# A two-layer transformer block on eight cores: layer 0's queries and keys projected transposed and placed by SBUF transfers, in one block with the attention

## The chip, the cores and the metric

The kernel runs on the eight cores of one Trainium2 chip. Every core computes all of layer 0 for all 1024 tokens; only in layer 1 does each core keep its own 128 rows. The cores exchange nothing. The metric is the device time of the slowest core in microseconds.

## The reference

What matters here is the attention of layer 0, on layer-normed tokens (1 x 1024 x 256, 16 heads of 16 dimensions):

```python
xn = _layernorm(x, axis=-1)
Q, K, V = (proj(Wq, bq), proj(Wk, bk), proj(Wv, bv))     # [b, 16, 1024, 16]
Q = _apply_rope(Q, cos, sin)      # pairs of even and odd dimensions are rotated
K = _apply_rope(K, cos, sin)
scores = jnp.einsum('bhqd,bhkd->bhqk', Q, K) * (1.0 / math.sqrt(D_K))
scores = jnp.where(causal[None, None], scores, -jnp.inf)
probs = jax.nn.softmax(scores, axis=-1)
att = jnp.einsum('bhqk,bhkd->bhqd', probs, V)
```

A quantised feed-forward gates it, and a second layer with 16 heads of 128 and a mixture of experts follows; the change doesn't touch them.

## The kernel before

Numbers are kept as a sum of a high part (rounded to TensorE's faster float32 form) and a low part, and a product takes three matmuls (hi hi, hi lo, lo hi): three_pass, L81.

norm_project0 is one block. SP issues all loads (L165) in the order x (four pairs of tiles), w0, identity, biases, rotary tables and the rest. DVE takes the statistics of all eight token tiles, one chain of six tiny operations turns them into scales (ACT's square root is L362), DVE normalises (L259), PE transposes (L176), ACT and DVE make the high and low parts (L368, L265). Then a loop over the eight token tiles of 128 tokens: PE projects queries and keys of a tile with the tokens in the partitions (six matmuls of 512 columns), DVE adds the bias (L294) and forms the cosine and the two sine products (L308, L309, L311), POOL adds them (L353), ACT makes two copies of the high part (L388), POOL the low part (L345), PE transposes the 16 blocks of 128x128 (to_rows, L209), and DVE and ACT evict them into the row layout qz and kz (L317, L380), three tiles later in PE's order (LAG). Values are projected at the end of the loop and stay in PSUM.

qz and kz are the operands of the scores. A pair of heads takes 128 partitions, 64 for each; of the 64 rows 48 hold high and low parts of 16 dimensions (queries: hi, hi, lo; keys: hi, lo, hi), and the last 16 rows hold two parts of the negated row maximum on the query side against ones on the key side, so that one matmul gives score minus maximum.

attention0 is a second block. It runs through eight phases (four heads, one half of the queries; the first half needs keys of the first half alone, the second half all keys) in 160 steps. In step n PE makes a piece of scores for the maxima (pieces, L513 to L521) and DVE reduces it (L654); the same PE loop makes the scores of step n - 39 (scores, L535 to L543), which ACT turns into exponentials (L609). So 39 steps have maxima only, and steps 160 to 198 have exponentials only. Three steps after the end of a phase PE transposes its maxima (POOL splits them, L637 and L640; ACT copies them, L616) and SP sends them into qz by two small transfers (L488). Six steps behind the exponentials PE multiplies by the values (L563). All PSUM banks stand in one ring of seven, in the order of the jobs:

```python
    LAG = 39
    LAG_PV = LAG + 6
    NB, NV, RING = 7, 4, 3
    M_STEP = [FIRST[p] + COUNT[p] + 3 for p in range(NP)]
```

Each engine runs its own instructions strictly in the order in which the code gives them; semaphores tie the engines.

Of the kernel before, what the change touches and what calls it, by code (L numbers as in the profile page):

```python
# [86 lines left out]
def project_values(pe, out, t, xn_hi, xn_lo, wv):  # L87

    cut = slice(t * P, t * P + P)
    three_pass(pe, out, [(xn_hi[:, k, cut], xn_lo[:, k, cut], wv["wv_hi"][:, k, :], wv["wv_lo"][:, k, :])  # L90
                         for k in range(NK)], stop=False)
    pe.matmul(out, wv["ident_r"][:, :], wv["bv_hi"][:, :], start=False, stop=False)
    return pe.matmul(out, wv["ident_r"][:, :], wv["bv_lo"][:, :], start=False, stop=True)


def norm_project0(nc, w, x0, xn_tok, xn_hi, xn_lo, ident, zero, qz, kz, vz, wv, v_raw):
# [5 lines left out]

    QK = 2 * H0 * DH0

    PAIR = 2
    PAIRS = NT // PAIR

    PROJ = 4
    LAG = PROJ - 1
    PER_BANK = NT // PROJ  # L110

    BY_DVE = 1
    with Scope(nc) as s:
        stats = s.sb("n0_stats", [P, NT, 6], F32)
        mv = s.sb("n0_mv", [P, NT, 2], F32)
        ln = s.sb("n0_ln", [P, 6, NT], F32)
        qk = s.sb("p0_qk", [P, 2, QK], F32)

        spare = xn_tok.rearrange("p t d -> p (t d)")
        t1 = spare[:, 0:2 * QK].rearrange("p (n c) -> p n c", n=2)  # L120
        rot = spare[:, 2 * QK:4 * QK].rearrange("p (n c) -> p n c", n=2)
        t2 = s.sb("p0_t2", [P, 2, QK], F32)
        zq = s.sb("p0_zq", [P, 2, H0, 4, DH0], F32R)
        zk = s.sb("p0_zk", [P, 2, H0, 4, DH0], F32R)
        proj = [v_raw[i // 2][:, i % 2 * QK:i % 2 * QK + QK] for i in range(PROJ)]

        tp = [s.ps(f"p0_tp{i}", [P, HALF]) for i in range(4)]
        stats_done, aggr_done, small_done = s.sem("n0_stats_done"), s.sem("n0_aggr_done"), s.sem("n0_small_done")
        sd_done, norm_done = s.sem("n0_sd_done"), s.sem("n0_norm_done")
        xT_ready, hi_done, lo_done = s.sem("n0_xT_ready"), s.sem("n0_hi_done"), s.sem("n0_lo_done")  # L130
        w_hi_done = s.sem("n0_w_hi_done")
        w_lo_done = {e: s.sem(f"n0_w_lo_{e}") for e in ("pool", "dve")}
        ones_done, zero_done = s.sem("n0_ones_done"), s.sem("n0_zero_done")
        masks_done = s.sem("n0_masks_done")
        proj_ready, qk_done, terms_done = s.sem("p0_proj_ready"), s.sem("p0_qk_done"), s.sem("p0_terms_done")
        rot_done, z_hi_done = s.sem("p0_rot_done"), s.sem("p0_z_hi_done")
        z_lo_done = s.sem("p0_z_lo_done")
        tp_ready, tp_act, tp_dve = s.sem("p0_tp_ready"), s.sem("p0_tp_act"), s.sem("p0_tp_dve")
        spare_done = s.sem("p0_spare_done")
        tok = lambda t: slice(t * P, t * P + P)  # L140

        def pairs(z):
            return z.rearrange("p h r d -> p (h r d)").rearrange("p (a c) -> p a c", c=P)

        def rotated(t, a, n):
            return rot[:, t % 2, a * D:a * D + D].rearrange("p (h d) -> p h d", h=H0)\
                .unsqueeze(2).broadcast_to([P, H0, n, DH0])

        def rows_to(b, t):

            at = slice(4 * (b % 2), 4 * (b % 2) + 4)
            return qz[:, t * P // HALF, at, t * P % HALF:t * P % HALF + P] if b < 2 else kz[:, at, tok(t)]

        def halves(t, a):

            z = (zq, zk)[a][:, t % 2]
            return (z[:, :, 0:2, :], z[:, :, 2:3, :]) if a == 0 else (z[:, :, 0:3:2, :], z[:, :, 1:2, :])

        with nc.Block() as block:  # L159

            @block.sync
            def _(sp):
                for sem, group in w["loads"]:
                    for out, src in group:
                        sp.dma_start(out, src).then_inc(sem, 16)  # L165
                for sem, group in w["loads"]:
                    sp.wait_ge(sem, 16 * len(group))

            @block.tensor
            def _(pe):  # L170
                def norm_transposed(b):
                    for t in range(PAIR * b, PAIR * b + PAIR):
                        pe.wait_ge(norm_done, t + 1)
                        for k in range(NK):
                            at = k * PAIR * P + t % PAIR * P
                            last = pe.transpose(tp[b][:, at:at + P], xn_tok[:, t, k * P:k * P + P], ident[:, :])  # L176
                    last.then_inc(xT_ready, 1)

                def project(t):
                    if t == 0:  # L180

                        pe.wait_ge(w_lo_done["pool"], 1)
                        pe.wait_ge(w_lo_done["dve"], 1)
                    if t >= PROJ:

                        pe.wait_ge(qk_done, t - PROJ + 1)

# [1541 lines left out]
```

## Time and profile before

| | us |
|---|---|
| median of three runs | 416.72 |
| lowest and highest | 414.88, 418.44 |
| profiled execution, its own time | 415.75 |
| its span on the slowest core (core 7) | 414.2 |
| spans of the other cores | 411.8 to 413.9 |

The span goes from the first to the last instruction of one core. Busy shares over the whole span are PE 86%, DVE 59%, ACT 46%, POOL 18%; they are means over stages of different kinds, so the stages are read one by one. A busy matmul may be waiting inside a pipeline. "PEclk" is the granted share of TensorE's clock (1.00 is 2.4 GHz, 0.50 is 1.2 GHz). Idle time is put down to what ended it.

### The profile page before, as it was taken

What the parts mean: (1) busy time and instruction counts of PE and PEld (TensorE: products, weight loads), DVE (VectorE), ACT (ScalarE), POOL (GpSimd) and SP (SyncE); (2) the same over time, 40 slices, a digit from 0 to 9 for tenths busy, and PEclk for the clock granted to TensorE, in tenths of its full rate; (3) what the DMA queues carried; (4) which work ended last, traced back from release to release, by engine and by line L of the source; (5) the groups of instructions that cost most, each with busy time, mean ns of one, the idle gap of its engine ahead of it and who ended that gap; (6) DMA issues with size and microseconds to landing.
All of it is one profiled execution on the core that took longest, in us unless ns stands there. A gap on an engine that the chain in (4) does not pass through costs nothing. (4 is left out here: it accounts for less than half of the span.)

```text
span 414.2 us, 7977 instructions; the slowest of 8 cores (411.8 to 414.2 us)
## 1 busy us (share of the span) xinstructions
PE 357.1 (86%) x2478; PEld 254.3 (61%) x2478; DVE 243.8 (59%) x476; ACT 191.7 (46%) x375; POOL 72.7 (18%) x108
## 2 busy tenths in 40 slices
PE   0286898899999999998869699998699999799996
PEld 0175797575466465553548588887588557356764
DVE  2789836986877878660006873658735432576540
ACT  0435564035766766768733333354233522454430
POOL 2267860000000000010000620203223113000000
PEclk9998998558999999999977989999979999999999
DMA  6800000000000000000009996000000000500000
GB/s 135 212 6 0 3 2 0 4 2 2 4 2 3 4 2 4 2 3 3 2 15 293 334 339 217 1 2 1 1 2 0 2 0 2 203 0 2 1 2 13
DMA packets 6296, 18.88 MB, mean 46 GB/s; under 512 B 1264, under 2 KB 3568, under 8 KB 5488
## 3 DMA queue, kind: packets, MB, share of 16 engines
q1 hardware_dynamic: 6256, 18.37, 14.6%
q8 instruction: 22, 0.36, 0.4%
q14 instruction: 18, 0.15, 0.1%
HBM read 18.11 MB, written 0.13 MB: 44 GB/s over the span
## 5 line engine op out<-in xcount | busy, mean ns | idle before, releaser
L654 DVE TENSOR_REDUCE a_part<-v_raw 128x4 f32<-128x512 f32 (+1 forms) x94 | 56.4, 633 | 10.2 <-PE v_raw L521 6.5
L609 ACT ACTIVATE a_prob<-v_raw 128x512 f32<-128x512 f32 (+1 forms) x89 | 46.2, 549 | 30.5 <-PE v_raw L543 22.3
L609 ACT ACTIVATE a_prob<-a_ring 128x512 f32<-128x512 f32 (+1 forms) x71 | 38.6, 569 | 21.6 <-PE a_ring L543 17.2
L654 DVE TENSOR_REDUCE a_part<-a_ring 128x4 f32<-128x512 f32 (+1 forms) x66 | 39.8, 628 | 13.4 <-PE a_ring L521 13.0
L513 PE MATMUL v_raw<-kz,qz 64*128 64x512 f32 (+3 forms) x113 | 44.1, 466 | 1.0 <-ACT vz L598 1.0
L563 PE MATMUL a_O<-a_prob,vz 128*32 128x512 f32 (+3 forms) x384 | 40.1, 505 | 3.8 <-ACT a_prob L609 3.7
L535 PE MATMUL v_raw<-qz,kz 64*128 64x512 f32 (+3 forms) x103 | 39.1, 431 | 1.4 <-DVE a_part L654 1.3
L535 PE MATMUL a_ring<-qz,kz 64*128 64x512 f32 (+3 forms) x89 | 32.1, 424 | 0.2 <-DVE a_part L654 0.2
L513 PE MATMUL a_ring<-kz,qz 64*128 64x512 f32 (+3 forms) x79 | 31.8, 468 | 0.3 <-PEq L159 0.3
L513 PEld LDWEIGHTS v_raw<-kz,qz 64*128 64x128 f32 x113 | 22.2, 215 | 16.2 <-issue 15.4
L1477 DVE TENSOR_REDUCE a_neg_max<-a_S 128x1 f32<-128x256 f32 (+3 forms) x16 | 13.2, 824 | 19.5 <-PE a_S L1379 19.5
L535 PEld LDWEIGHTS v_raw<-qz,kz 64*128 64x128 f32 x103 | 18.6, 193 | 8.1 <-issue 7.2
L1377 PE MATMUL a_S<-kT,qT 128*128 128x512 f32 (+1 forms) x48 | 20.1, 528 | 3.7 <-ACT a_prob L1452 2.7
L1452 ACT ACTIVATE a_prob<-a_S,a_neg_max 128x256 f32<-128x256 f32 (+3 forms) x16 | 12.7, 796 | 22.1 <-DVE a_neg_max L1477 22.0
L1095 POOL TENSOR_TENSOR b_rot<-b_t 128x512 f32<-128x512 f32 x12 | 15.3, 1276 | 42.2 <-DVE b_t L1200 40.2
L637 POOL CAST a_neg_parts<-a_neg 128x8 fp32r<-128x8 f32 x16 | 2.6, 190 | 114.2 <-DVE a_neg L664 114.2
L513 PEld LDWEIGHTS a_ring<-kz,qz 64*128 64x128 f32 x79 | 16.5, 217 | 9.2 <-issue 8.6
L1411 PE MATMUL a_O<-a_pT,first 128*128 128x512 f32 (+3 forms) x64 | 20.0, 436 | 0.7 <-DVE a_pT L1492 0.7
L176 PE MATMUL p_tp<-ident,second 128*128 128x128 f32 x16 | 4.3, 424 | 18.3 <-DVE second L259 18.3
L535 PEld LDWEIGHTS a_ring<-qz,kz 64*128 64x128 f32 x89 | 15.7, 191 | 5.9 <-issue 5.8
L81 PE MATMUL m_bank<-xn_hi,f_w_hi 128*128 128x512 f32 x48 | 19.1, 397 | 0.0
L81 PE MATMUL m_bank<-xn_lo,f_w_hi 128*128 128x512 f32 x48 | 19.0, 397 | 0.0
(230 smaller groups left out, 947.8 us busy)
## 6 DMA issues: line engine op xcount, KB each, us to landing
wf<-in_wf SPq DMA_DIRECT2D x6, 384.0 KB, 6.8
wq<-in_wq SPq DMA_DIRECT2D x1, 2048.0 KB, 29.8
a_wo<-in_wo SPq DMA_DIRECT2D x1, 2048.0 KB, 8.7
wd<-in_wd SPq DMA_DIRECT2D x1, 1792.0 KB, 25.7
wg<-in_wg SPq DMA_DIRECT2D x1, 1760.0 KB, 16.8
wu<-in_wu SPq DMA_DIRECT2D x1, 1760.0 KB, 21.4
first<-in_x_tok SPq DMA_DIRECT2D x4, 256.0 KB, 6.1
x_tok<-in_wkv SPq DMA_DIRECT2D x1, 1024.0 KB, 12.3
```

What stands on the lines that cost most here:

```text
L81: last = pe.matmul(out, a, b, start=start and n == 0, stop=stop and n == 3 * len(terms) - 1, skip_group_check=not check)
L176: last = pe.transpose(tp[b][:, at:at + P], xn_tok[:, t, k * P:k * P + P], ident[:, :])
L513: last = pe.matmul(bank[:, at:at + w], qz[rows, i // QBLOCKS, pair, i % QBLOCKS * P:i % QBLOCKS * P + P], kz[rows, pair, k:k + w], start=T ...
L535: last = pe.matmul(bank[:, at:at + w], kz[rows, pair, j * P:j * P + P], qz[rows, q // HALF, pair, q % HALF:q % HALF + w], start=True, stop ...
L563: last = pe.matmul(O[32 * hh:32 * hh + 32, q - c * HALF:q - c * HALF + w], vz[:, j, HG * g + hh, :], prob[:, quad % RING, hh, at:at + w], ...
L609: act.activation(prob[:, n // HG % RING, hh, 0:w], bank_of(("E", n))[:, 0:w], ACT.Exp).then_inc(exp_done, 1)
L654: dve.tensor_reduce(part[:, c, g % 2, by_side(hh), slot:slot + w // P], bank_of(("S", step))[:, 0:w].rearrange("p (b x) -> p b x", x=P), AX.X,
L1095: pool.tensor_tensor(rot[:, r % 2, :], t1[:, r % 2, :], t2[:, r % 2, :], ALU.add).then_inc(rot_done, 1)
L1377: pe.matmul(S[u % 2][:, at:to], qT[:, g, a, :, :].rearrange("p h i -> p (h i)"), kT[:, g, at:to], start=True, stop=to != n)
L1411: last = pe.matmul(O[:, a * P:QB * P], v[:, j, g * DH1:g * DH1 + DH1], pT[g % 2][:, j, a:QB, :].rearrange("p a c -> p (a c)"), start=j == ...
L1452: act.activation(prob[:, u % RP, 0:n], S[u % 2][:, 0:n], ACT.Exp, bias=neg_max[:, u:u + 1], accum_out=sums[:, u:u + 1]).then_inc(exp_done, 1)
L1477: dve.tensor_reduce(neg_max[:, u:u + 1], S[u % 2][:, 0:length(u)], AX.X, ALU.max, negate=True)\
```

## The change

One block, attention0, now does all of this. Tokens are taken in two halves of 512. The weights' columns are permuted (even dimensions, then odd, ordered by pair of heads), and the projection is made with dimensions in the partitions and 512 tokens in the columns: for each of the four units of PROJ (keys of the first half, queries of the first half, keys of the second, queries of the second) two groups of six matmuls, one of even dimensions and one of odd. The rotary tables are spread and transposed on the chip once (four ACT operations, sixteen transposes, four copies). DVE makes two products per group straight from PSUM, adding the bias as a per-partition scalar, and rotates the even half; POOL rotates the odd half. ACT makes the high part and POOL the low part, and 12 transfers per unit, each of 64 rows of 512 tokens (128 KB) to eight partitions by eight pairs of heads, put them in qz and kz. SP issues eight of them and ACT four. qz and half of kz are cleared by POOL, the other half of kz by DVE, ones are placed by two transfers. The phases' order is changed so that the two first need the first token half alone; the last unit is projected within steps 4 and 10, and four of the eight value tiles within steps 17 to 35. The scale of the scores moves into the exponential. Loads come in another order. The core of the diff (the removed block norm_project0 stands above in full):

```diff
-def norm_project0(nc, w, x0, xn_tok, xn_hi, xn_lo, ident, zero, qz, kz, vz, wv, v_raw):
...
-def attention0(nc, qz, kz, vz, v_raw, ident, diag_ident, diag_mask, diag_mask_t, att):
-    PHASES = ((0, 0), (0, 1), (1, 0), (1, 1), (2, 0), (2, 1), (3, 1), (3, 0))
+def attention0(nc, w, x0, xn_tok, xn_hi, xn_lo, ident, zero, qz, kz, vz, wv, diag_ident, diag_mask, diag_mask_t, att):
+    PROJ = ((1, 0), (0, 0), (1, 1), (0, 1))
+    PLACES = (((0, 0), (DH0, 0), (3 * DH0, 1)), ((0, 0), (DH0, 1), (3 * DH0, 0)))
+    PHASES = ((0, 0), (1, 0), (0, 1), (1, 1), (2, 0), (2, 1), (3, 1), (3, 0))
...
+    BEFORE = [("B", n) for n in range(2 * NC)] + [("X", 0), ("X", 1)] + [("J", j) for j in range(4)] + \
+             [("V", t) for t in range(TH)] + [("X", 2), ("X", 3), ("J", 4), ("J", 5)]
+    J_STEP = {6: 4, 7: 10}
+    V_STEP = {TH + n: 17 + 6 * n for n in range(NT - TH)}
...
+        def place(queue, u, odd, side, n):
+            kind, c = PROJ[u]
+            for row, part in PLACES[kind]:
+                if part == n:
+                    row += 64 * side + DH0 // 2 * odd
+                    to = slice(row, row + DH0 // 2)
+                    queue.dma_start(f32(qz[to, c, :, :] if kind == 0 else kz[to, :, half(c)]),
+                                    f32(split[64 * side:64 * side + 64, u % 2, odd, n, :])).then_inc(placed[u], 16)
...
             @block.sync
+                for u in range(len(PROJ)):
+                    for odd in range(2):
+                        sp.wait_ge(r_hi_done, 2 * u + odd + 1)
+                        place(sp, u, odd, 0, 0)
+                        sp.wait_ge(r_lo_done, 2 * u + odd + 1)
+                        for side in range(2):
+                            place(sp, u, odd, side, 1)
                 for p, (g, c) in enumerate(PHASES):
                     sp.wait_ge(m_done, p + 1)
...
             @block.tensor
+                def project(j):
+                    kind, c = PROJ[j // 2]
+                    bank = bank_free(("J", j))
...
+                    cols = slice(kind * D + j % 2 * P, kind * D + j % 2 * P + P)
+                    three_pass(pe, bank[:, :], [(w["w0_hi"][:, k, cols], w["w0_lo"][:, k, cols],
+                                                 xn_hi[:, k, half(c)], xn_lo[:, k, half(c)]) for k in range(NK)])\
+                        .then_inc(proj_ready, 1)
...
                 def pieces(n):
+                    if n == FIRST[p]:
+                        g, c = PHASES[p]
...
+                        for k in (2 * c, 2 * c + 1):
+                            pe.wait_ge(placed[k], 16 * 12)
...
             @block.scalar
+                def rotated_hi(u):
+                    for odd in range(2):
+                        act.wait_ge(rot_done[odd], u + 1)
+                        if u >= 2:
+                            act.wait_ge(placed[u - 2], 16 * 12)
+                        act.activation(split[:, u % 2, odd, 0, :], rot[:, u % 2, odd, :], ACT.Copy).then_inc(r_hi_done, 1)
+                    for odd in range(2):
+                        act.wait_ge(r_hi_done, 2 * u + odd + 1)
+                        place(act, u, odd, 1, 0)
...
+                for n in range(2 * NC):
+                    table_out(n)
+                deviation(0)
+                norm_hi(0)
+                norm_hi(1)
+                deviation(1)
...
+                rotated_hi(0)
+                value_out(0)
+                value_out(1)
+                rotated_hi(1)
+                value_out(2)
+                value_out(3)
+                norm_hi(2)
+                norm_hi(3)
...
+                rotated_hi(2)
                 for step in range(STEPS):
+                    if step == J_STEP[7] + 4:
+                        rotated_hi(3)
...
             @block.gpsimd
+                def rotated(u):
+                    pool.wait_ge(terms_done, 8 * (u // 2) + 4 * (u % 2) + 4)
+                    pool.tensor_tensor(rot[:, u % 2, 1, :], terms[:, u % 2, 2, :], terms[:, u % 2, 3, :], ALU.add)\
+                        .then_inc(rot_done[1], 1)
+                    for odd in range(2):
+                        pool.wait_ge(r_hi_done, 2 * u + odd + 1)
+                        pool.tensor_tensor(split[:, u % 2, odd, 1, :], rot[:, u % 2, odd, :], f32(split[:, u % 2, odd, 0, :]),
+                                           ALU.subtract).then_inc(r_lo_done, 1)
...
+                for t in range(TH, NT):
+                    normed(t)
+                rotated(0)
+                pool.wait_ge(*w["diag_loaded"])
+                for to, src in w["casts"]:
+                    pool.tensor_copy(to, src).then_inc(masks_done, 1)
+                rotated(1)
+                rotated(2)
+                rotated(3)
+                pool.memset(vz[:, :, :, DH0:2 * DH0], 1.0).then_inc(vz_set, 1)
+                negated(0)
...
             @block.vector
+                def rope(j):
+                    u, odd = j // 2, j % 2
...
+                    for n, table in ((odd, odd), (2 + odd, 1 - odd)):
+                        dve.scalar_tensor_tensor(terms[:, u % 2, n, :], bank_of(("J", j))[:, :], bias, tab[:, table, half(c)],
+                                                 ALU.add, ALU.mult).then_inc(terms_done, 1)
+                    if odd:
+                        dve.wait_ge(terms_done, 4 * u + 3)
+                        dve.tensor_tensor(rot[:, u % 2, 0, :], terms[:, u % 2, 0, :], terms[:, u % 2, 1, :], ALU.subtract)\
+                           .then_inc(rot_done[0], 1)
...
+                for j in range(4):
+                    rope(j)
+                norm_lo(2)
+                norm_lo(3)
+                rope(4)
+                rope(5)
                 for step in range(STEPS):
...
+                    for j in J_STEP:
+                        if J_STEP[j] + 2 == step:
+                            rope(j)
...
-            norm_project0(nc, w, x0, xn_tok, xn_hi, xn_lo, ident, zero, qz, kz, vz, wv, v_raw)
-            attention0(nc, qz, kz, vz, v_raw, ident, diag_ident, diag_mask, diag_mask_t, att)
+            w |= {"loads": x_half[0] + [(rope_loaded, rope), (w0_loaded, [(w["w0"], a["w0"][:, :, 0:2 * D])])] + x_half[1] +
+                           [(wv_loaded, values), (diag_loaded, diag), (rest_loaded, rest)],
...
+            attention0(nc, w, x0, xn_tok, xn_hi, xn_lo, ident, zero, qz, kz, vz, wv, diag_ident, diag_mask, diag_mask_t, att)
```

## Rows read from the trace of the kernel before

**Rows 1.** Busy time by stage; start:end, length, busy (instructions) of each engine, clock, DMA.

```profile
0.00:21.20 21.20, 2.90 (x12) 2.09 (x13) 10.22 (x32) 4.16 (x6) 5.49 (x11) 1.00 0.74 171
21.20:66.00 44.80, 37.78 (x246) 33.36 (x244) 30.36 (x45) 24.05 (x46) 29.84 (x40) 0.96 0.01 2
66.00:87.60 21.60, 18.98 (x118) 14.11 (x118) 20.64 (x39) 3.62 (x6) 1.21 (x5) 0.59 0.01 2
...
97.00:186.00 89.00, 85.74 (x923) 49.22 (x921) 69.62 (x130) 60.62 (x127) 3.83 (x23) 1.00 0.01 3
```

**Rows 2.** Groups by line up to 66 us; count, busy us, mean ns, idle before.

```profile
L353 POOL TENSOR_TENSOR second<-second,p_t 128x256 f32<-128x256 f32 x16 | 13.9, 885 | 2.2 <-DVE p_t L311 2.2
L209 PE MATMUL p_tp<-ident,p_zk 128*128 128x128 f32 x64 | 8.9, 286 | 0.0
L380 ACT ACTIVATE kz<-p_tp 128x512 fp32r<-128x512 f32 x16 | 8.8, 601 | 0.3 <-PE p_tp L209 0.3
...
L308 DVE TENSOR_TENSOR second<-p_qk,rope_c 128x512 f32<-128x512 f32 x8 | 7.5, 943 | 1.2 <-DVE p_qk L294 0.9 <-POOL second L353 0.2
...
L294 DVE TENSOR_TENSOR p_qk<-v_raw,bias 128x512 f32<-128x512 f32 x8 | 5.4, 681 | 2.0 <-PE v_raw L81 2.0
L388 ACT ACTIVATE p_zq<-second 128x512 fp32r<-128x512 f32 x8 | 5.1, 638 | 4.1 <-POOL second L353 4.1
```

**Rows 3.** Timeline, DVE: the bias addition of two successive token tiles; start us, us.

```profile
46.19 0.68 DVE L294 TENSOR_TENSOR p_qk<-v_raw,bias 128x512 f32<-128x512 f32 x1
...
50.59 0.67 DVE L294 TENSOR_TENSOR p_qk<-v_raw,bias 128x512 f32<-128x512 f32 x1
```

**Rows 4.** Busy time in a window of the loads; the last two are DMA share and GB/s.

```profile
11.00:13.00 2.00, 0.00 (x0) 0.00 (x0) 0.87 (x10) 0.94 (x1) 0.00 (x0) 1.00 0.99 343
```

**Rows 5.** Timeline of the head: statistics, square root, projection matmuls.

```profile
5.39 1.49 DVE L270 BATCH_NORM_STATS2 n_stats<-first 128x6 f32<-128x256 f32 x4 [5.39 <-DMA first<-in_x_tok]
...
9.69 1.46 DVE L270 BATCH_NORM_STATS2 n_stats<-first 128x6 f32<-128x256 f32 x4 [2.81 <-DMA first<-in_x_tok]
...
13.35 0.21 ACT L362 ACTIVATE n_ln<-n_ln 128x8 f32<-128x8 f32 x1
...
21.21 0.77 PE L81 MATMUL v_raw<-w_hi,xn_hi 128*128 128x512 f32 x1
...
22.21 0.63 PE L81 MATMUL v_raw<-w_hi,xn_lo 128*128 128x512 f32 x1
...
22.64 0.63 PE L81 MATMUL v_raw<-w_hi,xn_hi 128*128 128x512 f32 x1
...
25.51 0.39 PE L81 MATMUL v_raw<-w_hi,xn_lo 128*128 128x512 f32 x1
...
25.74 0.40 PE L81 MATMUL v_raw<-w_hi,xn_hi 128*128 128x512 f32 x1
```

**Rows 6.** Groups by line, POOL: the fill of vz and a subtraction of 512 columns.

```profile
L322 POOL MEMSET vz<- 128x2048 f32 x1 | 1.8, 1804 | 0.0
...
L328 POOL TENSOR_TENSOR w_lo<-first,w_hi 128x512 fp32r<-128x512 f32 x1 | 1.3, 1262 | 10.8 <-ACT w_hi L364 10.8
```

**Rows 7.** Maxima to qz: SP's two issues; GB/s in 40 slices of 92.5 to 95.0; one window.

```profile
92.68 1.26 SPq L488 DMA_DIRECT2D qz<-a_m_rows  x2
...
GB/s 0 0 262 0 0 0 0 0 0 0 0 0 0 0 0 0 0 0 0 0 0 0 0 33 33 33 33 0 0 0 0 0 0 8 33 25 41 25 0 0
...
93.90:94.20 0.30, 0.30 (x7) 0.29 (x5) 0.23 (x1) 0.16 (x1) 0.00 (x0) 0.50 0.10 27
```

**Rows 8.** First maxima, first exponential; windows: maxima on DVE alone, then all engines.

```profile
66.72 1.89 DVE L654 TENSOR_REDUCE a_part<-a_ring 128x4 f32<-128x512 f32 x3 [3.40 <-PE a_ring L521]
...
87.62 0.60 ACT L609 ACTIVATE a_prob<-v_raw 128x512 f32<-128x512 f32 x1 [12.09 <-PE v_raw L543]
...
66.70:80.20 13.50, 13.04 (x24) 0.61 0.01 3
...
70.00:87.60 17.60, 16.02 (x91) 11.84 (x89) 17.46 (x35) 0.27 (x1) 0.69 (x4) 0.50 0.01 2
```

More of the change, by code:

```diff
@@ L492, in _ @@
                     sp.wait_ge(m_placed[n], 16 * NP)
+                for sem, group in w["loads"]:
+                    sp.wait_ge(sem, 16 * len(group))
             @block.tensor
@@ new lines, in values @@
+                def values(t):
+                    bank = bank_free(("V", t))
+                    if t == 0:
+                        pe.wait_ge(wv_lo_done, 2)
+                        pe.wait_ge(w_hi_done, 2 * NK + 3)
+                    out = bank[:, 0:D]
+                    three_pass(pe, out, [(xn_hi[:, k, tok(t)], xn_lo[:, k, tok(t)], wv["wv_hi"][:, k, :], wv["wv_lo"][:, k, :])
+                                         for k in range(NK)], stop=False)
+                    pe.matmul(out, wv["ident_r"][:, :], wv["bv_hi"][:, :], start=False, stop=False)
+                    pe.matmul(out, wv["ident_r"][:, :], wv["bv_lo"][:, :], start=False, stop=True).then_inc(v_ready, 1)
@@ L581, in heads_transposed @@
                     last.then_inc(t_ready, 1)
+                pe.wait_ge(*w["ident_loaded"])
+                for kind, n in BEFORE:
+                    {"B": table_transposed, "X": norm_transposed, "J": project, "V": values}[kind](n)
                 for step in range(STEPS):
@@ new lines, in _ @@
+                for n, table in enumerate((w["rope_c"][:, :, 1, 0::2], w["rope_s"][:, :, 1, 1::2])):
+                    for side in range(2):
+                        act.activation(tab_tok[:, n, :, 64 * side:64 * side + 64].rearrange("p t (j a) -> p t j a", a=H0 // 2),
+                                       table.unsqueeze(3).broadcast_to([P, NT, DH0 // 2, H0 // 2]), ACT.Copy).then_inc(tab_set, 1)
+                act.wait_ge(*w["w0_loaded"])
+                for k in range(NK):
+                    for kind in range(2):
+                        cut = slice(kind * D, kind * D + D)
+                        act.activation(by_pair(w["w0_hi"][:, k, cut]), by_dim(w["w0"][:, k, cut]), ACT.Copy).then_inc(w_hi_done, 1)
@@ new lines, in rope @@
+                def rope(j):
+                    u, odd = j // 2, j % 2
+                    kind, c = PROJ[u]
+                    if j == 0:
+                        dve.wait_ge(tab_done, 2 * NC)
+                        dve.wait_ge(*w["bias_loaded"])
+                    dve.wait_ge(proj_ready, j + 1)
+                    if u >= 2 and not odd:
+                        dve.wait_ge(r_lo_done, 2 * u - 2)
+                    bias = w["bias"][:, kind, odd:odd + 1]
+                    for n, table in ((odd, odd), (2 + odd, 1 - odd)):
[5 more added lines that the diff above has]
+                           .then_inc(rot_done[0], 1)
@@ new lines, in _ @@
+                for n in range(1, 6):
+                    small(0, n)
+                for t in range(TH):
+                    normed(t)
+                norm_stats(1)
+                small(1, 0)
+                norm_lo(0)
+                small(1, 1)
+                norm_lo(1)
+                for n in range(2, 6):
+                    small(1, n)
+                dve.wait_ge(w_hi_done, 2 * NK + 2)
+                dve.tensor_tensor(wv["wv_lo"][:, :, :], w["wv"], f32(wv["wv_hi"][:, :, :]), ALU.subtract).then_inc(wv_lo_done, 1)
```

532 lines of the change are left out of this document (224 added, 308 removed).

## The prediction

> **What bounds the kernel now.** I read the table of stages first. Up to 21.2 us the core loads and normalises; from 21.2 to 66.0 it projects and rotates layer 0's queries and keys; then come 39 steps of the attention in which only row maxima are taken; a long stage with maxima and exponentials side by side follows [rows 1]. In the long stage PE is busy 85.7 of 89 us, so it sets the pace, and the change leaves its work as it is. In the projection stage PE's 37.8 of 44.8 us look like a bound too, but the groups by line say what it does: 128 transposes of 128x128, each behind a chain through DVE, POOL and ACT [rows 2]. Two successive token tiles begin 4.40 us apart on DVE (46.19 and 50.59) [rows 3]. So this stage is bound by a chain of four engines, and the reader is to see that the other three are far from full: DVE 30.4, ACT 24.1, POOL 29.8 of 44.8 us [rows 1].
>
> **What is removed.** All 128 transposes (64 for keys at 286 ns of overlapping busy time, 64 for queries), 32 evictions into query and key rows (16 of keys on ACT at 601 ns), 16 splits on ACT (638 ns), 32 POOL operations (16 sums at 885 ns and 16 low parts), 32 DVE operations (bias 681, cosine 943 ns and two of the sine) [rows 2]. In their place each of four units (keys, then queries, of each token half) has, for even and odd dimensions, six matmuls of 512 columns, as many in all as before; four DVE products that read PSUM and one table, which I price as the bias row, 0.68 us; one subtraction on DVE, one sum and two low parts on POOL (1.26 us for 128x512 [rows 6]), two splits on ACT (0.64 us), and 12 SBUF transfers of 128 KB, eight issued by SP and four by ACT.
>
> **The head.** x's first half is there at 5.39 us as before [rows 5]. ACT now stands behind the rotary tables and w0, 1.3 MB into the loads: x's 1.0 MB were there at 9.69 us, and the loads then run at 343 GB/s [rows 4, 5], so about 10.7 us; short ACT operations (3.7 us that nothing hides) follow, and the first square root is done near 14.6 us, against 13.56. From there to the first projection matmul the old path took 7.7 us [rows 5]; the new one drops half of the tiles and adds the second half's statistics (some 2 us). I take 21.2 us for the first matmul, as before, with 0 to 2 us for a late load. The first matmuls run at a pitch of 0.43 us and those after 25.5 us at 0.23 [rows 5], so the first pair of groups ends at 25.8; two DVE products (27.3), the subtraction (28.0) and ACT's split (28.7) lead to SP's first placement.
>
> **The transfers.** No row shows a 128 KB transfer within SBUF. The only one there is carries 8 KB to two partitions: issued at 92.68 us, its bytes are seen 1.3 us later at 33 GB/s, with 0.10 of the 16 engines busy over 0.30 us at a mean of 27 GB/s, so some 17 GB/s for each busy engine, in pieces of 512 B [rows 7]. The loads, in pieces of 2 KB and more, reach 343 GB/s with 0.99 of 16 engines busy, 21.7 GB/s each [rows 4]. The new pieces are 2 KB, so I take the loads' rate for an engine. How many engines? The 8 KB row has two at work and two destination partitions; placements go to eight partitions, so I take eight: 173 GB/s, 9.1 us for a unit's 1.57 MB. The ends are 33 GB/s (no more than that row's two engines) and 343 (sixteen). The Trainium skill, page "DMA: Bandwidth & Descriptors", section "Why a DMA increments its semaphore by 16 and not by 1", says that the count of engines is the largest up to 16 that divides the slowest dimension of both sides; by that rule 64 source and eight destination rows give eight, and the trace agrees with it (16 and 2 rows, two engines at work).
>
> With bytes flowing from 30.0 us, two units are placed at 30.0 + 18.2 = 48.2 us. SP's eight issues of 0.63 us [rows 7] a unit, 5.0 us, and ACT's 2.5 stay below 9.1. The other work ahead of step 0 ends at about the same time: ACT, which also issues transfers and copies values, reaches the second half's norm at 39 us, and the third unit's two matmul groups and products end near 47.4 us on DVE. With 0.3 us until a landing is seen and 0.7 of first pieces the first maximum is reduced at 49.2 us instead of 66.72 [rows 8]: **17.5 us gained**.
>
> **What is paid back.** (a) The fourth unit is projected inside steps 4 and 10; its four products and one subtraction stand on DVE between maxima, 4 x 0.68 + 0.69 = **3.4 us**, since DVE is full in this stage (20.6 of 21.6 us [rows 1]). (b) POOL's queue. The first phase's maxima are transposed by PE at step 15, behind POOL's negation; POOL has that behind the fourth unit's sum and low parts and a fill of vz. A step takes 13.5 / 24 = 0.56 us [rows 8]. DVE is through the last product at 49.2 + 13 x 0.56 + 2.7 = 59.2; POOL's sum (60.5), two low parts (63.1), fill (1.80 us, 64.9 [rows 6]) and four small operations follow, PE at 65.7, DVE's step 16 at 66.4. Without that it would have come to it at 61.6: **4.8 us** in which all of PE's queue behind the transpose stands still. If POOL gets there sooner, 0; if its operations stretch as the old sums did (885 ns for 256 columns, where 512 took 1.26 us [rows 2, 6]), 6. (c) Four value projections, 32 matmuls of 256 columns, move into steps 17 to 35. At 2.4 GHz they hide beside DVE. At 1.2 GHz, which is what the rows show while only maxima run [rows 8], 24 steps of pieces need 11.4 us by their columns and the values 6.8, together 18.2 against DVE's 13.4: 4.8 us. The stage before, with full-height matmuls, was granted 0.96 of the clock [rows 1]; the new one is a mixture, so I take the middle, **2.5 us**. (d) The third phase needs all four units. The fourth's splits end near 62 us, the engines are free of the third by 58, and 9.1 us later, at 71, it is placed; step 24 is due at 66.4 + 8 x 0.56 = 70.9. No charge, and no slack either. The transfers of the maxima stand behind it on SP and are due at step 39, 8 us later: no charge.
>
> The block boundary at 66 us goes, and is inside the 17.5. From step 39 on everything is as before. Sum: -17.5 + 3.4 + 4.8 + 2.5 = -6.8 us. The profiled execution took 415.75 us (414.2 of span), so 409.0; the median of the three runs lies 0.97 us above it, which gives **409.9**. A change under about 1% can't be told from none here (the runs reach from 414.88 to 418.44).
>
> **Rivals.** *The transfers are slow.* All 48 write into a few partitions each, and steps 24 to 204 wait for the last. With four units back to back the last is placed at 30.0 us + 6.29 MB / rate, and step 24 began at 80.2 us before [rows 8]; above 125 GB/s the change can gain, below it can't. At 100 GB/s the last lands at 92.9 us: 12.7 late, with (c) 432. At the 33 GB/s of two engines it would be far beyond. For it: the only transfer of its kind runs at 33 GB/s. Against: that one has two partitions and small pieces, and nothing shows that its engines waited. The Trainium skill, page "SBUF — State Buffer", section "Door 1: The DMA port swizzle", says that a transfer's rate follows the ports which its partitions reach: eight partitions reach two of sixteen, some 27 GB/s each, an estimate of 54 GB/s, 116 us for all units and some 485 us in all. No run here shows a transfer large enough to bear this out, and the 8 KB row, at 33 GB/s, is too small to settle it.
>
> *The gain is eaten.* With the 16.5 GB/s per engine that the 8 KB row gives, eight engines make 132 GB/s: the second unit is placed at 53.8, the first maximum reduced at 54.8 (11.9 gained), and after (a), (b) and a fourth unit that lands at 79.5, step 24 is 0.7 us ahead of before; with (c) 418.5. A load that delays the head by 2 us or a stretched POOL adds to the same case.
>
> *Better than forecast:* if (b) and (c) fall away, 402.6; with the loads earlier too, 400.
>
> **Chances.** Forecast case 0.50, its own range 400 to 413; eaten 0.18 (413 to 421); slow transfers 0.32 (from 421). Faster than 412.6: 0.48; between: 0.20; slower than 420.9: 0.32. The range for 8 in 10 goes from 400 to 432: it leaves out the better tail and transfers under 100 GB/s.
>
> **What would show it.** The changed trace should have its first maximum near 49 us, with the wait before it ended by a transfer; eight engines' share (0.5) from 30 to 48 us at some 170 GB/s; DVE idle for some 5 us after the sixteenth maximum, behind POOL; step 24 near 71 us; a clock of 0.5 until the first exponentials, at about 81 us instead of 87.62 [rows 8]; and the attention's end some 7 us earlier. The prediction is wrong if the transfers run at another rate, above all if they are bound by where they write, or if POOL and DVE slow each other through the head.

## The result, and the profile after

The changed kernel took 452.02 us (median of four runs, 450.84 to 466.31) against 417.45 (414.88 to 418.44) for the kernel before on the same chip: a ratio of 1.082, 95% interval 1.077 to 1.087. Forecast were 409.9, in a range from 400 to 432. In some executions of this kernel and of several below, and in all of experiment 5, some cores ran at a lower clock and took longer; medians and ranges include them, ratios and times named one by one leave them out.

The profiled execution took 452.95 us, its span 451.2 against 414.2. The stages first, by the same limits as before [rows 1] (start:end, length, busy us and instructions of each engine, clock, DMA share, GB/s):

```profile
core 6: us, PE busy (x) PEld busy (x) DVE busy (x) ACT busy (x) POOL busy (x), PEclk, DMA share, GB/s
0.00:21.20 21.20, 5.77 (x24) 4.66 (x24) 14.39 (x32) 9.02 (x17) 11.53 (x9) 1.00 0.74 165
21.20:66.00 44.80, 17.79 (x76) 14.66 (x76) 15.30 (x27) 9.04 (x20) 18.77 (x16) 0.72 0.41 63
66.00:87.60 21.60, 9.48 (x56) 7.17 (x57) 7.28 (x13) 0.00 (x0) 0.00 (x0) 0.58 0.53 84
97.00:186.00 89.00, 74.90 (x704) 46.77 (x704) 59.39 (x110) 42.67 (x88) 5.97 (x24) 0.85 0.12 18
```

Between 21.2 and 66 us PE's work fell from 37.8 to 17.8 us, DVE's from 30.4 to 15.3 (a part of it moved behind 66 us), and still the time rose: from 21.2 to 87.6 us no engine is busy half of the time. What they wait for, from 20 to 120 us (total, times, longest):

```profile
PE a_ring L337 <- DMA qz<-r_split: 37.3, 2, 27.7
...
ACT r_split L451 <- DMA kz<-r_split: 14.4, 1, 14.4
```

Both are placements. DVE's timeline (start us, us; in brackets the idle time before, and what ended it) answers to [rows 8]:

```profile
77.22 3.08 DVE L683 TENSOR_REDUCE a_part<-a_ring 128x4 f32<-128x512 f32 x5 [26.69 <-PE a_ring L345]
82.79 1.29 DVE L683 TENSOR_REDUCE a_part<-a_ring 128x4 f32<-128x512 f32 x2 [2.49 <-PE a_ring L345]
...
89.18 0.43 DVE L683 TENSOR_REDUCE a_part<-a_ring 128x2 f32<-128x256 f32 x1 [2.19 <-PE a_ring L345]
...
100.45 1.29 DVE L683 TENSOR_REDUCE a_part<-a_ring 128x4 f32<-128x512 f32 x2 [6.14 <-PE a_ring L345]
104.12 2.62 DVE L683 TENSOR_REDUCE a_part<-a_ring 128x4 f32<-128x512 f32 x6 [2.38 <-PE a_ring L345]
...
117.97 3.68 DVE L683 TENSOR_REDUCE a_part<-a_ring 128x4 f32<-128x512 f32 x6 [10.84 <-PE a_ring L337]
```

The first maximum comes at 77.22 instead of 66.72, step 24 at 117.97 instead of 80.79. The 80.20 of [rows 8] is too early by one maximum, since that window counts one which only begins at its end; this is the window of the kernel before with 24 whole ones:

```profile
66.70:80.79 14.09, 13.63 (x24) 0.61 0.01 3
```

From step 24 to the end both kernels need the same: 333.4 us before, 333.2 after. So the loss stands ahead of step 24: 10.5 us until the first maximum, 26.7 in the 24 steps. The last five waits above, 24.0 us together, and 3.4 of unit 4's products account for those 26.7. The cores of one execution lie up to 4 us apart (first maximum at 66.7 to 68.2 us before, at 73.2 to 77.2 after), and these two are the earliest and the latest. By the medians of the eight cores the first maximum is 6.9 us later, step 24 34.0 and the end 34.2, which is nearly all of the 34.6 between the two times.

Now the transfers, in stretches of the changed kernel (the last two columns are the share of the 16 DMA engines and GB/s):

```profile
34.00:48.00 14.00, 6.15 (x24) 4.96 (x23) 2.96 (x5) 3.84 (x9) 4.91 (x6) 0.63 0.53 65
48.00:52.00 4.00, 0.41 (x2) 0.00 (x0) 2.01 (x3) 0.00 (x0) 1.57 (x1) 0.92 0.53 109
52.00:58.00 6.00, 0.00 (x0) 0.00 (x0) 0.00 (x0) 0.89 (x2) 0.12 (x1) 0.50 0.53 108
...
66.00:76.00 10.00, 0.00 (x0) 0.00 (x0) 0.00 (x0) 0.00 (x0) 0.00 (x0) 0.50 0.53 96
...
89.00:93.00 4.00, 0.91 (x14) 0.57 (x11) 3.71 (x7) 0.34 (x1) 0.94 (x1) 0.91 0.07 10
96.00:117.00 21.00, 8.83 (x53) 7.52 (x53) 4.19 (x9) 1.03 (x3) 4.93 (x13) 0.50 0.50 70
```

The share is 0.53, eight engines and a little, as forecast; but these eight move 65 to 109 GB/s and not 173. A busy engine is no engine at its rate: the share is the same when the rate is 65 and when it is 109, so the share alone does not tell the rate. What sets it, experiments 1 and 3 show. Between 89 and 93 us next to nothing moves (10 GB/s), for unit 4's high part is split only then (SP's issues at 93.39).

### The profile page after: what moved, and what is told of

The parts are those of the page before. It is cut to its first block and busy times, and to the rows that moved or that the text cites. A ratio compares the mean times of both kernels' runs of the same rounds, so it can differ in the third digit from the quotient of the medians.

```text
span 451.2 us, 7708 instructions; the slowest of 8 cores (444.3 to 451.2 us)
## 1 busy us (share of the span) xinstructions
PE 349.5 (77%) x2366; PEld 244.0 (54%) x2366; DVE 235.7 (52%) x464; ACT 181.4 (40%) x361; POOL 74.6 (17%) x89
## 5 line engine op out<-in xcount | busy, mean ns | idle before, releaser
L683 DVE TENSOR_REDUCE a_part<-a_ring 128x4 f32<-128x512 f32 (+1 forms) x160 | 91.6, 631 | 68.7 <-PE a_ring L345 53.6
L512 ACT ACTIVATE a_prob<-a_ring 128x512 f32<-128x512 f32 (+1 forms) x160 | 80.9, 557 | 41.2 <-PE a_ring L367 29.6
L337 PE MATMUL a_ring<-kz,qz 64*128 64x512 f32 (+3 forms) x192 | 62.5, 446 | 37.4 <-DMA qz<-r_split 37.3
L337 PEld LDWEIGHTS a_ring<-kz,qz 64*128 64x128 f32 x192 | 33.4, 207 | 61.1 <-issue 59.8
L359 PE MATMUL a_ring<-qz,kz 64*128 64x512 f32 (+3 forms) x192 | 63.2, 420 | 2.2 <-DVE a_part L683 2.0
L342 PE MATMUL a_ring<-diag_mask,diag_ident 64*128 64x128 bf16 x128 | 28.1, 242 | 0.0
L451 ACT ACTIVATE r_split<-a_prob 128x512 fp32r<-128x512 f32 x8 | 4.8, 628 | 53.2 <-DVE a_prob L644 37.8
L367 PE MATMUL a_ring<-diag_mask_t,diag_ident 64*128 64x128 bf16 x128 | 26.1, 221 | 0.0
L364 PE MATMUL a_ring<-diag_mask_t,diag_ident 64*128 64x64 bf16 x128 | 24.3, 203 | 0.0
L345 PE MATMUL a_ring<-diag_mask,diag_ident 64*128 64x64 bf16 x128 | 23.6, 199 | 0.0
L1130 POOL TENSOR_TENSOR b_rot<-b_t 128x512 f32<-128x512 f32 x12 | 15.3, 1277 | 40.6 <-DVE b_t L1235 38.6
L81 PE MATMUL m_bank<-xn_hi,wf_lo 128*128 128x512 f32 x48 | 19.2, 399 | 0.0
```

Of the source, the lines that this page charges most:

```text
L81: last = pe.matmul(out, a, b, start=start and n == 0, stop=stop and n == 3 * len(terms) - 1, skip_group_check=not check)
L337: last = pe.matmul(bank[:, at:at + w_], qz[rows, i // QBLOCKS, pair, i % QBLOCKS * P:i % QBLOCKS * P + P], kz[rows, pair, k:k + w_], start ...
L342: pe.matmul(bank[:, at - P:at], diag_ident[rows, 0, :], diag_mask[rows, 0, :], start=False, stop=False)
L345: last = pe.matmul(bank[:, at - P // 2:at], diag_ident[rows, 1, :], diag_mask[rows, 1, P // 2:P], start=False, stop=True)
L359: last = pe.matmul(bank[:, at:at + w_], kz[rows, pair, j * P:j * P + P], qz[rows, q // HALF, pair, q % HALF:q % HALF + w_], start=True, st ...
L364: pe.matmul(bank[:, at:at + P // 2], diag_ident[rows, 0, :], diag_mask_t[rows, 0, 0:P // 2], start=False, stop=False)
```

## The experiments

All but the two that measure transfers alone compute the whole reference. The text quoted under each was written before it ran. In the code "..." stands for lines left out.

**1. Eight rows four apart.** The changed kernel, with other destination partitions (EXTRA, the place of the maxima's two rows, makes room for them):

```
-    EXTRA = 2 * DH0
+    EXTRA = 34
...
-                    row += 64 * side + DH0 // 2 * odd
-                    to = slice(row, row + DH0 // 2)
+                    i = 2 * (0, 1, None, 2)[row // DH0] + odd
+                    row = 64 * side + 32 * (i // 4) + i % 4
+                    to = slice(row, row + 29, 4)
```

> The changed kernel with one edit: the eight destination partitions of a transfer are four apart (0, 4, ... 28) instead of neighbours; bytes, count, queues and issues stay. Theory W (a transfer is bound by where it writes: neighbours share a way into SBUF, as the changed trace's 54 to 66 GB/s on one side and 107 to 110 on both say): the eight engines run free, 150 to 195 GB/s, two units placed near 50 us, step 24 near 72 us, time 406 to 414. Rival E (an engine is slow within SBUF whatever the rows are): still 55 to 110 GB/s, 450. Rival Q (the queues' issues, 7 to 10 us a unit on SP, are the bound): 450 too, with issues as long as now.

Measured: 419.27 us, ratio 1.000 (0.996 to 1.004). Window and first maximum:

```profile
34.00:48.00 14.00, 5.12 (x20) 4.04 (x19) 2.19 (x4) 3.85 (x9) 4.63 (x6) 0.64 0.52 169
```
```profile
52.92 3.08 DVE L684 TENSOR_REDUCE a_part<-a_ring 128x4 f32<-128x512 f32 x5 [1.90 <-PE a_ring L346]
```

Same bytes, issues, engines (0.52), another set of rows: 169 GB/s instead of 65. The first maximum comes 24 us sooner. Theory W is shown for the rate, and E and Q fall. Step 24 comes at 84.18 (W: near 72), and the time is 5 us above what W expected: the interleaving, below, costs more than forecast.

**2. Sixteen rows, both sides in one transfer.**

```
...
-                    to = slice(row, row + DH0 // 2)
+                    to = slice(i, i + 121, 8)      # i as above; 24 transfers of 256 KB, all on SP
...
```

> The changed kernel with one transfer for both sides: 16 destination partitions eight apart, 256 KB, 24 transfers instead of 48, all issued by SP. W: rate no lower than with step four, so 404 to 414. E: sixteen engines instead of eight, so about twice the rate of now, 110 to 220 GB/s: 415 to 430. Q: half of the issues, 420 to 435.

Measured: 413.03 us, ratio 0.989 (0.982 to 0.997).

```profile
30.00:34.00 4.00, 3.65 (x32) 3.40 (x30) 2.17 (x2) 1.39 (x3) 4.00 (x6) 1.00 0.99 245
```
```profile
46.43 3.08 DVE L679 TENSOR_REDUCE a_part<-a_ring 128x4 f32<-128x512 f32 x5 [1.22 <-PE a_ring L344]
51.23 1.29 DVE L679 TENSOR_REDUCE a_part<-a_ring 128x4 f32<-128x512 f32 x2 [1.72 <-PE a_ring L344]
...
57.56 0.42 DVE L679 TENSOR_REDUCE a_part<-a_ring 128x2 f32<-128x256 f32 x1 [2.14 <-PE a_ring L344]
...
68.83 1.29 DVE L679 TENSOR_REDUCE a_part<-a_ring 128x4 f32<-128x512 f32 x2 [6.14 <-PE a_ring L344]
72.50 2.61 DVE L679 TENSOR_REDUCE a_part<-a_ring 128x4 f32<-128x512 f32 x6 [2.38 <-PE a_ring L344]
...
76.75 12.71 DVE L679 TENSOR_REDUCE a_part<-a_ring 128x4 f32<-128x512 f32 x22 [1.25 <-PE a_ring L336]
```

The time is within W's 404 to 414. This stretch is the fastest; from 34 to 46 us the rate is 182 GB/s. With such transfers the first maximum comes 20.3 us sooner than before, and of these only 4.0 are left at step 24: 13.6 of waits and 3.4 of products stand between.

**3. Transfers alone.** Six transfers of a kind, each group after the last had landed; no part of the reference is computed and the output is zeros.

> No part of the reference is computed (the output is zeros): eight groups of six transfers within SBUF, each group alone, 128 KB each (256 KB where 128 partitions are read). W: to 8 neighbouring partitions 55 GB/s (14 us a group); to 8 partitions four apart 150 to 195 (4 to 5 us); to 8 partitions sixteen apart about 110; 64 partitions to the same 64 some 200; from 8 neighbouring partitions to 64: 55 if reads are bound like writes, 150 or more if not; 128 to 128 over 300; to 16 partitions eight apart some 200; neighbours on both sides from two queues 110 in all. E: the first three groups alike, and 128 to 128 twice their rate.

Stretches within the groups, in order: eight neighbouring rows; eight rows four apart; sixteen apart; 64 rows to 64; *from* eight neighbouring rows to 64; 128 to 128; 16 rows eight apart; last, twice, SP and ACT at once to eight neighbours on either side:

```profile
12.00:20.00 8.00, 0.00 (x0) 0.00 (x0) 1.00 0.54 55
24.50:28.00 3.50, 0.00 (x0) 0.00 (x0) 1.00 0.48 163
32.00:36.00 4.00, 0.00 (x0) 0.00 (x0) 1.00 0.54 100
40.50:42.50 2.00, 0.00 (x0) 0.00 (x0) 1.00 0.89 204
48.00:58.00 10.00, 0.00 (x0) 0.00 (x0) 1.00 0.46 50
63.50:66.50 3.00, 0.00 (x0) 0.00 (x0) 1.00 1.02 381
71.00:76.00 5.00, 0.00 (x0) 0.00 (x0) 1.00 1.08 196
82.00:85.00 3.00, 0.00 (x0) 0.00 (x0) 1.00 0.55 61
91.50:95.00 3.50, 0.00 (x0) 0.00 (x0) 1.00 0.53 99
```

Eight engines (0.48 to 0.54) carry 55, 163 or 100 GB/s by the rows alone, so E falls, and reading from eight neighbours is as slow (50). At eight rows four apart a busy engine makes some 21 GB/s (163 by 0.48 of 16), as in the loads [rows 4]. Both sides at once do not simply add up, as W had it: the last group runs at 61 GB/s, later at 99, and why is not settled. The Trainium skill, page "SBUF — State Buffer", section "Door 1: The DMA port swizzle", counts the ports that the rows reach: two for eight neighbours, eight for eight rows four apart, four for sixteen apart, eight for 64 rows, sixteen for 128. At its 27 GB/s each that gives estimates of 54, 216, 108, 216 and 432. The runs have 55, 163, 100, 204 and 381: within 12%, but for the eight rows four apart.

**4. POOL's queue in another order** (on the kernel of experiment 2):

```
+                pool.memset(vz[:, :, :, DH0:2 * DH0], 1.0).then_inc(vz_set, 1)
+                summed(3)            # rotated(3) is cut in two: the sum, and the low parts
+                negated(0)
+                lows(3)
-                rotated(3)
-                pool.memset(vz[:, :, :, DH0:2 * DH0], 1.0).then_inc(vz_set, 1)
-                negated(0)
```

> The kernel with 16-row transfers (413.03 us) with POOL's queue in another order: the fill of vz ahead of the steps, and the negation of the first phase's maxima between unit 4's sum and its two low parts. Nothing else. Theory B (part b of the prediction: the stall of 6.14 us before step 16 is PE's transpose waiting behind unit 4's low parts and the fill): the negation comes right behind the sum, about 62.0 us instead of 66.1, step 16 near 64.7 instead of 68.8, and about 4 us off the whole: 409. Rival L (unit 4's placement takes the stall's place, since its low parts now start 0.6 us later): step 16 at 64.7, but step 24 still at about 76.8 with a wait ended by a transfer, 413. Rival C (the stall is the half clock and the pieces, not POOL): step 16 stays near 68.8.

Measured: 409.42 us, ratio 0.981 (0.974 to 0.987).

```profile
67.26 1.29 DVE L686 TENSOR_REDUCE a_part<-a_ring 128x4 f32<-128x512 f32 x2 [1.95 <-PE a_ring L344]
...
75.18 10.34 DVE L686 TENSOR_REDUCE a_part<-a_ring 128x4 f32<-128x512 f32 x17 [1.25 <-PE a_ring L336]
```

The wait goes from 6.14 to 1.95 us, by the 4.2 of theory B, and on all eight cores alike; nothing takes its place at step 24. On this core step 24 moves by 1.6 only: the first maximum is 1.3 us later, at 47.74, and the wait behind the first projection 1.2 longer. By the medians of the eight cores step 24 comes 3.8 us sooner (73.4 instead of 77.2) and the span is 4.7 shorter.

**5. Unit 4 ahead of step 0** (on the kernel of experiment 2), run twice:

```
+ BEFORE += [("J", 6), ("J", 7)];  J_STEP = {}
+ DVE: rope(6), rope(7) behind rope(5);  ACT: rotated_hi(3) ahead of the steps
```

> The kernel with 16-row transfers (413.03 us) with unit 4 projected and rotated ahead of step 0 instead of in steps 4 to 14. Theory A (parts a and b are waits of the interleaving: 3.4 us of DVE, the two stops of 1.7 and 2.1 us behind PE's projections, and 6.1 us behind POOL): the first maximum comes about 3.5 us later, near 50, for PE and DVE do unit 4 first; step 24 comes near 50 + 13.5 + 2.5 = 66, not 76.75, and the whole takes 401 to 405. Rival L (the fourth unit's transfers, or the half clock of PE with the value projections, hold step 24 anyway): step 24 at 70 or later, 408 or more. Rival K (a later first phase keeps the clock at half for longer and the next stage gives the gain back): step 24 near 66 but the end less than 5 us earlier.

> The same kernel as the one with unit 4 alone ahead of step 0, again, since its first call gave no ratio. Theory A: the whole at 400 to 405, ratio 0.960 to 0.972. Rival L or K: 408 or more, 0.978 or above.

No ratio came out (410.38 to 428.82 us in twelve executions). In the first run's trace the first maximum comes at 49.43 (forecast near 50) and step 24 at 66.75 (near 66), in the second's at 47.66 and 64.98: by these traces theory A holds up to step 24. By the medians of the eight cores the two spans are 398.4 and 398.2 us, against 407.8 in experiment 2, as theory A has it (8 to 12 less); of the whole time it is not shown.

**6. The head's order too.** As 5; besides, PE transposes the second token half before the values, ACT copies it right behind unit 1's split, and POOL converts the masks after unit 2:

```
+ BEFORE: ... J3, X2, X3, V0 to V3, J4 to J7
+ ACT: rotated_hi(0), norm_hi(2), norm_hi(3), value_out(0) ...
+ POOL: rotated(0), rotated(1), masks' casts, rotated(2) ...
```

> As the run with unit 4 ahead of step 0, and besides the second token half is normalised and transposed before the values of the first half, ACT copies it ahead of them, and POOL converts the masks after unit 2's low parts instead of before its sum. Theory H (the head's chain through ACT and POOL, not PE or DVE, sets when units 2 to 4 are ready): all four units' products are done on DVE by about 42 us, the first two units are placed near 43, the first maximum comes at 43 to 44 and step 24 at 59 to 61; 394 to 398. Rival T (transfers of 16 rows bound the head: 3.15 MB at 245 GB/s from 29 us, so they end at 42 at the earliest and at 46 as before if their issue is the limit): first maximum at 46, 398 to 401. Rival N: the conversions of the masks now hold the first piece; first maximum at 47 or later.

Measured: 403.46 us, ratio 0.962 (0.956 to 0.968); profiled span 398.4.

```profile
48.28 6.20 DVE L680 TENSOR_REDUCE a_part<-a_ring 128x4 f32<-128x512 f32 x12 [5.47 <-PE a_ring L344]
...
65.62 12.71 DVE L680 TENSOR_REDUCE a_part<-a_ring 128x4 f32<-128x512 f32 x22 [1.25 <-PE a_ring L336]
```
```profile
PE a_ring L336 <- DMA qz<-r_split: 7.9, 1, 7.9
```

Both theories had a half: all products are done on DVE at 42.8, as H said, and then DVE waits 5.47 us behind PE, which waits for transfers, as T said: from 32 to 47 us the DMA share is 1.05 at 228 GB/s. Rival N falls: POOL is through the masks at 37.0. Step 24 is 5 to 7 us later than H's.

**7. The second half's values ahead of step 0, too** (V_STEP = {}, V4 to V7 behind J7), run twice:

> As the run before it in this list (second half early, unit 4 ahead of step 0), and besides the values of the second token half are projected ahead of step 0 instead of in steps 17 to 35. Theory V (part c of the prediction: at the half clock pieces and values together need more than DVE's pace, 2 to 5 us): with the values done in PE's wait for the first transfers, steps 16 to 39 lose their stops and the whole gains 2 to 4 us over the run before. Rival P (PE has no idle time left there): the first maximum moves back by the values' 3.4 to 6.8 us and the sum is zero or a loss.

> The same kernel as the one with the second half's values ahead of step 0, again, in five rounds, to give its ratio to the kernel before an interval. Theory V: 396 to 400 against 416 to 418, a ratio of 0.950 to 0.960, and below the run with the values in steps 17 to 35 (0.962). Rival P (no gain from the values): 0.960 to 0.966.

First run: 397.20 and 399.45 us. Second run: 396.50 us, ratio 0.952 (0.947 to 0.956), against 0.962 (0.956 to 0.968) in experiment 6; the intervals just meet. Trace of the second:

```profile
46.92 6.20 DVE L682 TENSOR_REDUCE a_part<-a_ring 128x4 f32<-128x512 f32 x12 [3.59 <-PE a_ring L344]
...
60.83 5.47 DVE L682 TENSOR_REDUCE a_part<-a_ring 128x4 f32<-128x512 f32 x9 [0.30 <-PE a_ring L336]
```

The 24 steps now take 13.9 us, as before the change (14.1), where experiment 6 took 17.3: the values cost 3.4 us, and theory V holds. This is faster than both kernels of the case.

**8. The same order with the change's own transfers** (all of 5 to 7, and eight neighbouring rows on two queues):

> The changed kernel with its own 128 KB transfers of eight neighbouring rows on both queues, but with every reordering of the best run: unit 4 and the second half's values ahead of step 0, the second half normalised early, the masks converted later. Theory W (the eight-row transfers alone set the changed kernel's time): the last transfer still lands near 112 to 117 us, step 24 comes there, and the whole takes 440 to 452; the same reordering that takes 14 us off the kernel with 16-row transfers is worth at most a few here. Rival O (it is the order of the work and the waits in it, and the transfers only follow from late splits): most of the loss goes, 425 or less.

Measured: 437.09 and 437.71 us.

```profile
74.15 6.20 DVE L686 TENSOR_REDUCE a_part<-a_ring 128x4 f32<-128x512 f32 x12 [27.38 <-PE a_ring L345]
...
103.89 11.61 DVE L686 TENSOR_REDUCE a_part<-a_ring 128x4 f32<-128x512 f32 x19 [16.14 <-PE a_ring L337]
```
```profile
PE a_ring L337 <- DMA qz<-r_split: 42.0, 2, 25.1
```
```profile
60.00:100.00 40.00, 11.63 (x97) 9.87 (x97) 12.96 (x26) 3.00 (x6) 7.40 (x14) 0.50 0.54 93
```

Neither theory had it. W was wrong in that the order is worth some 14 us here as well: unit 4 is split sooner (SP issues it from 73.64), so the engines run on without the gap at 89 us, the rate is higher (93 GB/s; from 32 to 117 us of the changed kernel 75), and step 24 comes at 103.89. That both sides overlap more is a guess. But 20 us of loss against the kernel before stay. Experiment 7 has the same order and other transfers (rows, count, queues) and is 41 us faster; the two waits for placements, 27.38 and 16.14 us, are 3.59 and 0.30 there, which is 39.6 of the 41.

**9. Rows four further on in every second transfer**, with transfers alone (as 3) and in the kernel of experiment 7:

```
+    EXTRA = 3;  ROW = ((0, 5), (4, 2), None, (1, 6))
...
-                    i = 2 * (0, 1, None, 2)[row // DH0] + odd
+                    i = ROW[row // DH0][odd]
...
```

> No part of the reference is computed; the output is zeros. Groups of six transfers on one queue, each group after the last has landed: 16 rows eight apart, always the same rows; the same but every second transfer four rows further on; 128 rows; the second again; the first again; then 16 rows on SP and 16 rows four further on ACT at once. Theory W (rows four apart from another set are reached another way, and the way in is the limit, not the engines, which had a share of 1.08 at 196 GB/s for 16 rows and 1.02 at 381 for 128): the first and fifth group run at 190 to 205 GB/s, the alternating ones at 280 to 380, the two queues together at 300 or more. Rival G (16 descriptions of 16 KB each are slow in the engines themselves): all of them 190 to 210. The Trainium skill, page SBUF — State Buffer, section Door 1: The DMA port swizzle, has 16 rows eight apart on eight of the 16 ports and the rows four further on the other eight, so it goes with theory W.

> The best run so far (396.5 us, first maximum at 46.92 after 3.59 us in which DVE waits, 226 GB/s from 32 to 48 us) with the rows numbered anew, so that of two successive transfers the second mostly lands four rows further on: rows 0, 4, 1 for the even dimensions and 5, 2, 6 for the odd ones, each with steps of eight. Same bytes, same issues, same order. Theory W: the rate in that stretch rises to 270 or more, DVE's wait before the first maximum falls under 1.5 us, and the whole gains 2 to 3.5 us, 393 to 395. Rival G (the engines or SP's issues limit): 226 to 240 GB/s and 395 to 398.

Alone: always the same 16 rows; alternating; 128 rows; two queues at once:

```profile
9.50:14.00 4.50, 0.00 (x0) 0.00 (x0) 1.00 1.08 196
19.00:23.50 4.50, 0.00 (x0) 0.00 (x0) 1.00 1.07 238
26.50:29.50 3.00, 0.00 (x0) 0.00 (x0) 1.00 1.03 382
52.00:60.00 8.00, 0.00 (x0) 0.00 (x0) 1.00 1.05 283
```

In the kernel: 397.91 us, ratio 0.952 (0.947 to 0.956), 231 GB/s from 32 to 48 us against 226, and DVE waits 5.09 us before the first maximum where W had under 1.5: no change. Alternating helps a little when nothing else does it (196 to 238; two queues 283), less than W said, and the kernel's own numbering already mixed the rows. Why 16 rows stay under 128 rows' 382 GB/s at the same share is not settled.

## Why the prediction was wrong, point by point

The table has first maximum, step 24 and the rest of the span on the slowest core of the profiled execution of each kernel (us):

| kernel | first maximum | step 24 | between | rest |
|---|---|---|---|---|
| before | 66.72 | 80.79 | 14.1 | 333.4 |
| after | 77.22 | 117.97 | 40.8 | 333.2 |
| 1, rows four apart | 52.92 | 84.18 | 31.3 | 332.3 |
| 2, sixteen rows | 46.43 | 76.75 | 30.3 | 333.0 |
| 4, POOL's order | 47.74 | 75.18 | 27.4 | 329.9 |
| 6, unit 4 and head | 48.28 | 65.62 | 17.3 | 332.8 |
| 7, values too | 46.92 | 60.83 | 13.9 | 331.2 |
| 8, order, own transfers | 74.15 | 103.89 | 29.7 | 332.0 |

In experiment 4 the rest is some 3 us shorter than in experiment 2. From the last exponential to the feed-forward's first product on POOL that core took 48.5 us at a granted clock of 0.96, where experiment 2 took 52.8 at 0.84; why is open.

*The transfers' rate: the step that failed.* I took eight engines at the loads' 21.7 GB/s, 173 GB/s. Eight were at work, and they made 65 to 109, since eight neighbouring rows take in only 55 whatever the engines could do; two transfers at once on two sides make 61 to 99. The 3.15 MB of two units needed 44 us (32 to 76) instead of 18; from 58 us on the third unit's first transfers ran beside them (85 GB/s in all). I read the 8 KB row [rows 7], 33 GB/s into two partitions, as two engines at work; its other reading, two partitions, was the one that mattered, as experiments 1 and 3 have it. Where the rate was mended and little else (experiment 1, 169 GB/s), the first maximum came at 52.92, 3.7 from the forecast 49.2, and DVE was through the third unit's products only at 51.0 (forecast 47.4). So the rate of an engine was sized right (some 21 GB/s in experiment 3 as well); left out was that the rows limit it.

*The rival "slow transfers" was the right one.* Step 24 waited for the last transfer, as it says. The four units' 6.29 MB landed from 32 to about 116 us, 75 GB/s. Put into its formula this gives 30.0 + 83.9 = 113.9 us, 33.7 late, and with (c) and the execution's offset 452.9; measured were 452.0. That they agree to 1 us is partly luck: the rate is taken from the same trace, gap at 89 us included; step 24 came at 117.97, 4 us behind the formula; and (c), which the formula adds, is not seen behind step 24 (333.2 us against 333.4). The 485 us by 54 GB/s in the same rival did not come, since the rate was mostly above 54 (109 from 48 to 52 us). The rival had a chance of 0.32, but the range ended at 432, its price at 100 GB/s, though nothing in the trace excluded less.

*(d) no charge: wrong with the rate.* Step 24 waited 10.84 us for unit 4. With 16 rows (experiment 2) the wait there is 1.25 us and ends with PE.

*(a) 3.4 us: half of it.* DVE's five operations took what was forecast (0.70 each, priced 0.68). Left out was PE: each group of six matmuls stands in PE's queue ahead of the next pieces, and DVE ran dry for 2.49 and 2.19 us (1.72 and 2.14 in experiment 2). So (a) was 8.1.

*(b) 4.8 us: the right wait, 6.14 measured.* POOL's chain is the forecast one:

```profile
92.06 1.58 POOL L546 TENSOR_TENSOR a_prob<-a_prob 128x512 f32<-128x512 f32 x1 [31.69 <-DVE a_prob L639]
93.60 2.48 POOL L550 TENSOR_TENSOR r_split<-a_prob,r_split 128x512 fp32r<-128x512 f32 x2
96.02 1.80 POOL L575 MEMSET vz<- 128x2048 f32 x1
97.77 0.32 POOL L561 CAST a_neg_parts<-a_neg 128x8 fp32r<-128x8 f32 x2
```

The rest is PE: from its transpose at 98.72 to step 16 at 100.45 pass 1.7 us at the half clock, where I had 0.7. Experiment 4 shows the cause.

*(c) 2.5 us: 3.4 to 3.6*, by experiment 7 against 6, and by the waits of 2.38 and 1.25 in experiment 2.

*The head.* The first projection matmul came at 22.77 in this execution (forecast 21.2, "with 0 to 2 us for a late load"), for the square root ended at 16.6 instead of 14.6; in experiment 2 it came at 20.37. The first splits follow as forecast (30.14 after a late start; 28.04 in experiment 2). From PE's first piece (76.16) to the first maximum 1.1 us passed, where I had 0.7; the 0.3 until a landing is seen no run singles out.

*The clock.* Mostly 0.50 while only maxima run (0.50 from 96 to 117 us, but 0.91 from 89 to 93), as forecast. The exponentials began at 126.19, where 81 was forecast, since step 24 was late. That the half clock is why (b) and (c) came out above the forecast is argued; no run shows it.

*A step.* The 0.56 us divide 13.5 us by 24; the window holds 23 whole maxima, so a step is 0.59 and step 24 was due 0.6 us later. It decides nothing.

So with about the rate that I had assumed the change as written gains nothing (experiment 1, ratio 1.000), and with a better one 1% (experiment 2): (a) and (b) took 5 to 6 us more than their charges, (c) 1 more. A gain is there once transfers and order are both mended: experiment 7's 396.5 us, some 16 below experiment 2.

## What to carry to other kernels

A transfer within SBUF is priced by the rows it reads and writes, not by how many engines it keeps busy: here eight neighbouring rows took 55 GB/s, eight rows four apart 163, at about the same share. Before a layout is made to depend on such transfers, the destination rows are a free choice and worth choosing. And work that is interleaved between steps is to be charged on every queue it stands in: here DVE's 3.4 us had 4.7 on PE and 6.1 on POOL beside them.

## What the runs showed of the hardware

Reading from eight neighbouring rows is as slow as writing to them (50 GB/s). An issue on SP, with transfers alone, took some 0.6 us whatever the destination rows (median 601 ns of the 36 in experiment 3 that do not read from eight rows), as priced; in the kernels it took up to 3.9 us (qz, at 42.62) while earlier transfers were under way:

```profile
L116 SPq DMA_DIRECT2D dst<-src x36: 525/601/782, 6.4 to 71.3; - x36
```

POOL's normalisation of a 128x256 tile took 1.35 us. With PE idle from 52 to 76 us its granted clock was 0.50, and it stayed there through the first pieces and projection matmuls, until about 82 us (0.98 from 82 to 84).
